# Graph aggregation with a gated residual norm: six blocks woven through half of x, halved splits and a written-out schedule

**Trace summary.** One profiled execution on the slowest core, in us unless ns is written; L12 is line 12 of the kernel. 1 busy time (PEld: TensorE's weight loads), 2 busy tenths in 40 slices (PEclk: granted clock), 3 DMA queues, 4 the chain that ended last, 5 costly groups with the idle time before them and its releaser, 6 DMA issues.

```text
span 731.4 us, 9102 instructions
## 1 busy us (share of the span) xinstructions
PE 716.0 (98%) x3224; PEld 593.3 (81%) x3224; DVE 637.9 (87%) x577; ACT 553.5 (76%) x440; POOL 50.7 (7%) x20
## 2 busy tenths in 40 slices
PE   5999999999999999999999999999999999999996
PEld 4778888788888888888888888888888888888885
DVE  5988999998989888999898888898888989889885
ACT  5877777878787877778787877777787777877773
POOL 0000000010101010110101010010100101010010
PEclk9999999999999999999999999999999999999998
DMA  8999999999999999999999999999999999999920
GB/s 359 417 419 417 420 417 419 422 420 422 421 421 418 411 361 401 347 411 379 386 378 383 386 391 374 423 356 406 358 386 417 348 408 372 378 404 369 408 116 26
DMA packets 42231, 277.47 MB, mean 379 GB/s; under 512 B 4816, under 2 KB 5200, under 8 KB 9680
## 3 DMA queue, kind: packets, MB, share of 16 engines
q1 hardware_dynamic: 39744, 272.91, 93.3%
q10 hardware_dynamic: 2448, 4.03, 1.5%
HBM read 272.73 MB, written 4.19 MB: 379 GB/s over the span
## 4 chain that ended last, share of the span: by engine, by line
PE 81%; DMA 14%; DVE 2%; ACT 2%; SPq 1%; issue 0%; DVEq 0%; ACTq 0%
PE y_acc L548 78%; DMA adj_raw<-adj_groups 14%; DVE adj_low L377 2%; PE agg L527 2%; ACT adj_high L246 2%; PE y_acc L581 1%; SPq L193 0%; SPq L208 0%; DVE x_stage L403 0%; ACT x_stage L307 0%; DVE y_t L400 0%; SPq L199 0%; SPq L201 0%; DVE stats L422 0%; ACT x_stage L279 0%
## 5 line engine op out<-in xcount | busy, mean ns | idle before, releaser
L377 DVE TENSOR_TENSOR adj_low<-adj_raw,adj_high 128x2048 fp32r<-128x2048 f32 (+1 forms) x261 | 580.8, 2251 | 77.2 <-ACT adj_high L246 76.5
L246 ACT ACTIVATE adj_high<-adj_raw 128x2048 fp32r<-128x2048 f32 (+1 forms) x261 | 489.9, 1884 | 148.9 <-PE y_acc L548 116.5
L548 PE MATMUL y_acc<-adj_high,x_high 128*128 128x512 f32 x1016 | 398.4, 392 | 9.3 <-DVE adj_low L377 9.2
L548 PE MATMUL y_acc<-adj_low,x_high 128*128 128x512 f32 x1016 | 396.4, 390 | 0.0
L548 PE MATMUL y_acc<-adj_high,x_low 128*128 128x512 f32 x1016 | 396.3, 390 | 0.0
L548 PEld LDWEIGHTS y_acc<-adj_high,x_high 128*128 128x128 f32 x1016 | 191.3, 188 | 51.5 <-issue 10.8
L548 PEld LDWEIGHTS y_acc<-adj_high,x_low 128*128 128x128 f32 x1016 | 191.3, 188 | 40.0
L548 PEld LDWEIGHTS y_acc<-adj_low,x_high 128*128 128x128 f32 x1016 | 191.3, 188 | 38.9
L611 POOL TENSOR_TENSOR residual<-x_high,x_low 128x512 f32<-128x512 f32 x16 | 50.5, 3156 | 651.8 <-DVE rows L403 275.7
L307 ACT ACTIVATE rows<-rows,shift,rstd 128x128 f32<-128x128 f32 x32 | 13.2, 484 | 7.3 <-DVE shift L465 7.3
L527 PEld LDWEIGHTS agg<-weights,y_t 128*128 128x128 f32 x128 | 16.7, 191 | 1.9 <-DVE y_t L400 0.7
(11 more groups left out here) (27 smaller groups left out, 56.8 us busy)
## 6 DMA issues: line engine op xcount, KB each, us to landing
adj_raw<-adj_groups SPq DMA_DIRECT2D x254, 1024.0 KB, 7.8
x_stage<-x_rows SPq DMA_DIRECT2D x16, 256.0 KB, 17.1
adj_raw<-adj_groups SPq DMA_DIRECT2D x4, 512.0 KB, 5.5
out_rows<-rows ACTq DMA_DIRECT2D x8, 256.0 KB, 7.2
out_rows<-x_stage ACTq DMA_DIRECT2D x7, 256.0 KB, 7.0
out_rows<-x_stage SPq DMA_DIRECT2D x2, 128.0 KB, 1.7
weights<-w_agg ACTq DMA_DIRECT2D x1, 64.0 KB, 4.7
gate_logits<-gate_w ACTq DMA_DIRECT2D x1, 32.0 KB, 3.1
```

Source lines behind the costliest of these rows:

```text
L246: nc.scalar.activation(adj_high[:, ring_slot, part], adj_raw[:, slot, part], ACT.Copy).then_inc(high_ready, end - first)
L377: nc.vector.tensor_tensor(adj_low[:, g % RING, part], adj_raw[:, g % SLOTS, part], adj_high[:, g % RING, part].bitcast(F32), ALU.subtract)\
L548: last = nc.tensor.matmul(y_acc[:, bank, :], x_part[:, chunk, :], adj_part[:, g % RING, part], start=(chunk == 0 and n == 0), stop=(chunk ...
```

**Timings so far.**

| what | value |
|---|---|
| median of 3 runs | 733.23 us (733.1 to 733.31) |
| the profiled execution | 733.16 us |
| its span in the profile | 731.4 us |
| TensorE matmul busy | 716.0 us (98%) |
| VectorE busy | 637.9 us (87%) |
| ScalarE busy | 553.5 us (76%) |
| read from HBM | 272.73 MB, 379 GB/s over the span |
| matmul idle before line 548 | 9.3 us, nearly all at the start |

**Reference program.**

```python
agg = relu((adj @ x) @ W_agg)
s = sigmoid(w)[:, None]
out = layernorm(x + s * agg + (1 - s) * x)      # over the 128 features
```

**Change tried.**

- Six blocks are woven instead of three, through the first half of x only (units 0 to 47); then the second half of x goes through blocks 0 to 2 (48 to 71) and 3 to 5 (72 to 95). A unit is one group of one block. y_acc has 6 PSUM banks instead of 4, agg 2 instead of 4.
- Loads stay 1 MB; in the first 40 units both splits are made in halves of two chunks.
- For each unit TensorE does the two products with the high part first and waits for the low part only ahead of the third.
- Twelve products on a tile of ones run ahead of the first group, ScalarE's first table load is set off at the start, and the gate's logits and the weights are loaded behind unit 48.
- Block ends lie at least 11 units apart instead of 12, and the whole schedule is one unrolled pass over 256 units.

```diff
-WOVEN = 3
-WOVEN_GROUPS = WOVEN * GROUPS
-ORDER = [(n % WOVEN, n // WOVEN) for n in range(WOVEN_GROUPS)] + \
+WOVEN = 6
+ORDER = [(b, g) for g in range(GROUPS // 2) for b in range(WOVEN)] + \
+        [(b, g) for g in range(GROUPS // 2, GROUPS) for b in range(WOVEN // 2)] + \
+        [(b, g) for g in range(GROUPS // 2, GROUPS) for b in range(WOVEN // 2, WOVEN)] + \
         [(b, g) for b in range(WOVEN, BLOCKS) for g in range(GROUPS)]
-BANKS = 4
+UNITS = len(ORDER)
+UNTIL = [ORDER.index((b, GROUPS - 1)) + 1 for b in range(BLOCKS)]
+X_PIECE = {n: g for n, (b, g) in enumerate(ORDER) if b == 0}
+BANKS = 6
+def bank_of(b):
+    return b % BANKS
...
+HALVED = 40
+WARM_UPS = 12
...
-SPACING = 12
...
+SPACING = 11
+BEGINS = []
+for block_ in range(BLOCKS):
+    BEGINS.append(max([UNTIL[block_] + RING] + [begins + SPACING for begins in BEGINS[-1:]]))
+assert all(BEGINS[b] < ORDER.index((b + BANKS, 0)) for b in range(BLOCKS - BANKS))
+assert AT.store <= SPACING
+ENDS = Steps(*({BEGINS[b] + after: b for b in range(LAST)} for after in AT))
+LOGITS_UNIT = 48
+GATE_UNIT = 60
+KEEP_UNIT = 64
...
-        agg = psum("agg", [P, TILES, BLOCK])
+        agg = psum("agg", [P, TILES, BLOCK // 2])
+        last_agg = [agg[:, 0, 0:D], y_acc[:, SPARE_BANKS[0], 0:D],
+                    agg[:, 2, 0:D], y_acc[:, SPARE_BANKS[1], 0:D]]
...
+            for n in range(UNITS):
+                if n in X_PIECE:
+                    load_x(X_PIECE[n])
                 if n == 0:
-                    load_pieces(0, 0, first_piece_landed)
-                    continue
-                if n >= SLOTS:
-                    free_slot(n // SLOTS, n % SLOTS)
-                load(n // SLOTS, n % SLOTS)
-            end = BLOCKS * SLOT_ROUNDS - 1
-            with sp.Fori(WOVEN * SLOT_ROUNDS, end) as r:
-                for s in range(SLOTS):
-                    free_slot(r, s)
-                    load(r, s)
-            for s in range(SLOTS - 1):
-                free_slot(end, s)
-                load(end, s)
-            free_slot(end, SLOTS - 1)
-            load_pieces(end, SLOTS - 1, last_piece_landed)
+                    load_pieces(n, first_piece_landed)
+                elif n == UNITS - 1:
+                    load_pieces(n, last_piece_landed)
+                else:
+                    load(n)
+                if n == LOGITS_UNIT:
+                    sp.dma_start(gate_logits[:, :, :], gate_w).then_inc(logits_landed, 16)
+                    sp.dma_start(weights[:, :], w_agg).then_inc(weights_landed, 16)
...
+            def split_unit(n, in_pieces=False, early=None):
+                landed = 16 * (n // SLOTS + 1)
+                if early is None:
+                    act.wait_ge(adj_landed[n % SLOTS], landed)
+                else:
                     act.wait_ge(early, 16)
-                else:
-                    act.wait_ge(adj_landed[slot], 16 * (round_ + 1))
-                if has_before:
-                    act.wait_ge(group_used, RING * (s * ROUNDS + g // RING - 1) + g % RING + 1)
-                split_high(g % RING, slot, 0, EDGE if in_pieces else GROUP_CHUNKS)
+                if n >= RING:
+                    act.wait_ge(group_used, n - RING + 1)
+                split_high(n % RING, n % SLOTS, 0, EDGE if in_pieces else GROUP_CHUNKS)
                 if in_pieces:
                     if early is not None:
-                        act.wait_ge(adj_landed[slot], 16 * (round_ + 1))
-                    split_high(g % RING, slot, EDGE, GROUP_CHUNKS)
+                        act.wait_ge(adj_landed[n % SLOTS], landed)
+                    split_high(n % RING, n % SLOTS, EDGE, GROUP_CHUNKS)
...
-            act.dma_start(gate_logits[:, :, :], gate_w).then_inc(logits_landed, 16)
-            act.dma_start(weights[:, :], w_agg).then_inc(weights_landed, 16)
...
+            act.wait_ge(eps_ready, 1)
+            nc.scalar.activation(std[:, 0:1], eps[:, 0:1], ACT.Copy)
...
+                early = {0: first_piece_landed, UNITS - 1: last_piece_landed}.get(n)
+                split_unit(n, in_pieces=n < HALVED or n >= UNITS - RING, early=early)
...
+            nc.vector.memset(adj_low[:, RING - 1, 0:BLOCK].bitcast(F32), 1.0).then_inc(ones_ready, 1)
+            for n in range(UNITS):
+                if n in X_PIECE:
+                    split_x_low(X_PIECE[n])
+                if n == RING - 1:
+                    dve.wait_ge(warmed_up, 1)
...
+                split_unit(n, in_pieces=n < HALVED or n >= UNITS - RING)
...
-            def multiply(s, g, chunk_group, bank, stop_at=CHUNKS):
-                for c in range(GROUP_CHUNKS):
-                    chunk = chunk_group * GROUP_CHUNKS + c
-                    if c % EDGE == 0:
-                        pe.wait_ge(low_ready, CHUNKS * s + GROUP_CHUNKS * g + c + EDGE)
-                    part = slice(c * BLOCK, (c + 1) * BLOCK)
-                    for n, (x_part, adj_part) in enumerate(
-                            ((x_high, adj_high), (x_high, adj_low), (x_low, adj_high))):
-                        last = nc.tensor.matmul(y_acc[:, bank, :], x_part[:, chunk, :],
-                                                adj_part[:, g % RING, part],
-                                                start=(chunk == 0 and n == 0),
-                                                stop=(chunk == stop_at - 1 and n == 2))
+            def multiply(n, b, g, stop_at=CHUNKS, size=GROUP_CHUNKS):
+                before = GROUP_CHUNKS * n
+                x_before = GROUP_CHUNKS * g
+                pieces = [range(c, c + size) for c in range(0, GROUP_CHUNKS, size)]
+                with_x = n in X_PIECE
+                def product(c, x_part, adj_part, start=False, stop=False):
+                    return nc.tensor.matmul(y_acc[:, bank_of(b), :], x_part[:, x_before + c, :],
+                                            adj_part[:, n % RING, c * BLOCK:(c + 1) * BLOCK],
+                                            start=start, stop=stop)
+                if g == 0 and b >= BANKS:
+                    pe.wait_ge(y_copied, TILES * (b - BANKS + 1))
+                if with_x:
+                    pe.wait_ge(x_high_ready, x_before + GROUP_CHUNKS)
+                for piece in pieces:
+                    pe.wait_ge(high_ready, before + piece.stop)
+                    for c in piece:
+                        product(c, x_high, adj_high, start=x_before + c == 0)
+                    if with_x:
+                        pe.wait_ge(x_low_ready, x_before + GROUP_CHUNKS)
+                    for c in piece:
+                        product(c, x_low, adj_high)
+                for piece in pieces:
+                    pe.wait_ge(low_ready, before + piece.stop)
+                    for c in piece:
+                        last = product(c, x_high, adj_low, stop=x_before + c == stop_at - 1)
                 last.then_inc(group_used, 1)
...
+            pe.wait_ge(ones_ready, 1)
+            for n in range(WARM_UPS):
+                warm = nc.tensor.matmul(agg[:, 0:2, :].rearrange("p t d -> p (t d)"),
+                                        adj_low[:, RING - 1, 0:P],
+                                        adj_low[:, RING - 1, 0:BLOCK], start=True, stop=True)
+            warm.then_inc(warmed_up, 1)
...
+                if n in ENDS.product:
+                    end_block(ENDS.product[n])
+                multiply(n, b, g, stop_at=CHUNKS - (HALVED_ROWS * GROUP_CHUNKS if b == LAST else 0),
+                         size=EDGE if n < HALVED or n >= UNITS - RING else GROUP_CHUNKS)
```

More of the change, by code:

```diff
@@ L55 @@
 AT = Steps(copy=0, product=0, gate=4, mix=5, stats=6, root=8, invert=9, normalize=10, store=11)
-SPACING = 12
[L60 to L85, removed]
+SPACING = 11
[8 more added lines that the diff above has]
+KEEP_UNIT = 64
+assert KEEP_UNIT < BEGINS[0]
 LAST_BANK = bank_of(LAST)
 HALF_BANKS = (bank_of(LAST - 3), bank_of(LAST - 2))
+SPARE_BANKS = (bank_of(LAST - 5), bank_of(LAST - 4))
 def build(nc, adj_groups, x_rows, gate_w, w_agg, out_rows):
@@ L269, in split_x_high, with copy_y, gate_tile, rows_stored @@
                   .then_inc(x_high_ready, GROUP_CHUNKS)
-            def copy_y(b, bank, rest=0):
-                act.wait_ge(group_used, groups_until(b) - rest)
-                nc.scalar.activation(y_t.rearrange("d t p -> d (t p)"), y_acc[:, bank, :], ACT.Copy)\
+            def copy_y(b, rest=0):
+                act.wait_ge(group_used, UNTIL[b] - rest)
+                nc.scalar.activation(y_t.rearrange("d t p -> d (t p)"), y_acc[:, bank_of(b), :], ACT.Copy)\
                   .then_inc(y_copied, TILES)
-            def gate_tile(b, parity, t):
-                nc.scalar.activation(rows[parity][:, t, :], agg[:, t, 0:D], ACT.Relu,
+            def gate_tile(b, t):
+                parity = b % 2
+                source = last_agg[t] if b == LAST else agg[:, t, 0:D]
+                nc.scalar.activation(rows[parity][:, t, :], source, ACT.Relu,
                                      scale=gate[:, b, t:t + 1]).then_inc(gated_ready, 1)
```

(170 more changed lines are left out.)

67 lines of the change are left out of this document (28 added, 39 removed).

**Outcome.** New time over old: 0.9932, so faster.

The changed kernel takes 728.30 us (median of 4 runs, 727.89 to 728.79) against 733.24 us before (733.1 to 733.31). The ratio is 0.9932, with a 95% interval from 0.992 to 0.9944: 4.9 us less. The profiled execution took 727.89 us and its span is 726.0 us, against 731.4 us before.

The account below looks back on a forecast made before the run. Loads bounded the kernel until 136.06 us, TensorE alone afterwards. A start near 10.7 us, 44 groups at 2.72 us and 0.2 us of waits put group 45 at 130.6 us, 5.5 us earlier: 727.8 us, between 726.5 and 730.5.

Parts of the forecast that it names:

- the gain reaches the end: Behind group 45 TensorE has the same products, block ends and tail, so the 5.5 us gained there reach the end.
- the kernel before 136 us follows the loads: Before 136.06 us, three groups and one x piece take about 8.1 us against TensorE's 8.16; the queue never leads.
- eight pieces of x fewer in the first 45 groups free about 5 us: Eight x pieces, about 5 us of transfers, move to units 48 to 72; landings allow group 45 at about 127 us.
- group 45 starts at 130.6 us: Group 1's first half ready near 10.7 us, 44 groups at 2.72 us, 0.2 us waits: 130.6 instead of 136.06 us.
- warm-ups take out most of the half-speed start: At the start, first products came 0.45 us apart; warm-ups remove most, but group 1's first half is ready near 10.7 us.
- the strongest danger: Block ends every 11 groups or the new product order widen spacing by 0.003 us each: 9 us, 737 us; slower 0.04.
- the gain, 5.5 us forecast: Group 45 at 130.6 us instead of 136.06, 5.5 us less, carried to the end of the kernel.

**Why the prediction was right.**

The main cause: TensorE starts its second group earlier and then waits less for splits and landings. It needs 2.72 us for a group in both kernels. Before, it started the second group at 13.98 us and lost 2.4 us in waits up to group 45 (groups counted from 0 in the order of the work). Now it starts the second group at 10.57 us and loses 0.5 us. Together that puts group 45 at 130.82 us instead of 136.06 us, and these 5.2 us are the gain at the end (5.3 us in the profiled executions, 4.9 us in the medians, 733.24 to 728.30 us). Neither the new order of units nor the new start gives it alone. With the order of units alone the kernel took 731.91 us: it lost nothing on the way, but started the second group at 13.85 us. With everything but the order it took 731.58 us: it started the second group at 10.70 us, but lost 2.7 us in waits up to group 45 and 0.8 us inside it.

**That the gain reaches the end, as TensorE's work behind it is the same: right.** In the profiled executions of the changed kernel, and of the same kernel without warm-ups, with the old order of products, with the order of units alone and with whole splits, the third group started at 13.60, 14.86, 15.11, 16.71 and 16.32 us. The work on the last block's halved splits began 699.2 to 699.5 us later in all five, so a late start goes to the end in full.

**That the kernel before 136 us follows the loads, and each group pays its landing and both splits: right in the balance, too strong in the rest.** Three megabytes and a piece of x cost about 8.1 us and TensorE's three groups 8.16 us, so a lag taken on at the start is not made up. But the lag is a delay, and hardly a standstill: TensorE took 122.1 us for 44 groups that take 119.7 us at its own pace. And what held it at 136.06 us was no landing by itself (see the last point).

**That eight pieces of x fewer in the first 45 groups free about 5 us, and landings allow group 45 near 127 us: right.** Its load was split from 124.92 to 126.84 us, 4.0 us ahead of TensorE.

**That group 45 starts at 130.6 us, 44 groups of 2.72 us behind a start near 10.7 us, with 0.2 us for waits: right within 0.2 us.** It started at 130.82 us. Two small misses offset each other in part: the start came at 10.57 us, and the waits took 0.5 us.

**That warm-ups take out most of the half-speed start, while group 1's landing caps what they bring: right.** Without them the kernel took 729.35 us, 1.05 us more, although they shorten unit 0 by over 2 us. With the halved splits alone taken away it took 729.47 us, 1.2 us more. With the old order of products put back alone it took 730.01 us, 1.7 us more; most of that was a wait for the second split, and about 0.3 us a clock that fell behind that wait. These prices are not to be added: each acts on the same few microseconds ahead of unit 2.

**That the strongest danger was wider product spacing or ends 11 units apart: it did not come.** 132 products took 29.93 us and 192 took 43.53 us, both 0.227 us each, as before.

**Sized too large by 0.6 us: the gain, 5.5 us forecast and 4.9 us measured.** In the profiled executions the gain was 5.3 us, short of the forecast mostly by the waits that took 0.5 us and not 0.2 us. The profiled execution took 727.89 us, 0.1 us from the forecast, but it was the fastest of four, which reach to 728.79 us. Their mean granted clock (0.997 or 0.998) does not follow their times. A likely cause is the landing of group 1, which the forecast took from one trace: in the five profiled executions of kernels woven by six, its split began at 9.46, 9.49, 9.63, 10.01 and 10.90 us, and such a delay goes to the end. That this makes the spread of the runs is argued, not shown, since of the changed kernel's runs only the fastest has a trace.

**Not seen: what held group 45 was a collision of two engines.** In the kernel before, GpSimd's first addition ran from 132.48 us, just ahead of VectorE's split of that group, which took 3.3 us instead of 2.3 us. TensorE could have taken the group at 135.45 us, when its products before were done, and a split of 2.3 us would have been ready by then. It started at 136.06 us. So the collision cost 0.6 us of the 5.2 us, and without it that landing would have held nothing. With three blocks woven and that addition held back, the split took 2.29 us, TensorE did not wait there, and the median fell from 731.58 to 730.78 us. The collision still occurs in the changed kernel: GpSimd starts at 192.19 us and the split beside it takes 3.27 us. By then TensorE has a lead, and nothing waits. The forecast sum did not need the split's length, since it took the 136.06 us from the trace and rebuilt only the new start.

**What to carry to other kernels.**

Where a stage's loads and its compute cost nearly the same, look at when the compute may begin and whether the loads ever get ahead: a lag taken on at the start goes to the end. An early start is partly lost if loads bind later, and freed bandwidth brings less if the start is late, so cost such a change as a whole and not part by part. A chain of waits says what came last, not how long the engine stood still for it; start times say that. Before calling a landing the cause of a wait, look at every engine's instruction lengths on that stretch of the chain; one longer than its neighbours has a cause of its own.

**What the runs showed of the hardware.**

**GpSimd and VectorE.** An addition of GpSimd with two operands in SBUF took 1.29 us when it started 0.18 us ahead of a split of VectorE, and that split, also with two operands in SBUF, took 3.27 us instead of 2.29 us. Later additions, among VectorE's splits, took 3.28 us (the median of all sixteen). The Trainium skill, "SBUF — State Buffer", section "Who interferes with whom", says that a VectorE instruction with two SBUF inputs contends with a GpSimd instruction that reads SBUF, and that the order of issue decides which of the two blocks. The runs agree: the split was longer by 0.98 us, near the 1.11 us that GpSimd had left when the split began.

**The clock after a short pause.** With warm-ups until 6.2 us and the next product at 7.96 us, the granted clock of 8 to 12 us was between the two levels (0.63 and 0.52 in two stretches of 2 us), and the products from 8.9 to 11.5 us came 0.43 us apart, the spacing at 1.2 GHz. The first three products behind the pause still came at full pace. With an idle time of 0.17 us the clock stayed at 1.00. In the kernel with whole splits TensorE paused 1.36 us inside its first group, until 9.54 us, and its next products still came at full pace. So a short pause may lower the clock or not; what decides it was not tested. But at the start of a trace the granted clock is no sure guide. Here is the row of 10 to 12 us of the kernel before (length, TensorE busy (count), granted clock, DMA share, GB/s):

```profile
...
10.00:12.00 2.00, 2.00 (x6) 1.00 0.99 408
...
```

It says 1.00, while its products come 0.43 us apart. There the starts of the products say it.

**The spacing of products.** In steady work they came 0.227 us apart, in either order of the three products of a chunk. The Trainium skill, "TensorE: Matmul & The Clock Gate", section "Wait — 56ns, not 53.3ns?", gives 426.7 ns for 512 columns at 1.2 GHz, which the 0.43 us here agree with, and 215.7 ns at 2.4 GHz. No run here shows that second figure: these float32r products, each with a weight load, took 11 ns more in every kernel. Against the page's figure that is an estimated 34 us over 3048 products. Why they take longer was not tested.
